# Twelve single w_qkv transfers, no GpSimd sums of the exponentials, and new orders, takers and banks in an attention and ternary FFN block

## What was changed

w_qkv comes in twelve transfers of one 128x512 chunk where there were eight (four of one chunk, four of two). No half is in `SUMMED`, so the `pre` sums (three on POOL, one on DVE) are gone and `den` of half 0 takes both tiles' exponentials, as half 1 did. All five lists have new orders: which engine takes a step changes (a `round` of w1 goes from DVE to ACT), the step `mean 0` of w1 stands between the maxima, tile 1 goes ahead of tile 0 from the projection on, and all banks are dealt anew. `h_base` counts the semaphore of the h chain by the new order of the tiles. The number of `w_int` slots, the sizes of the steps and the arithmetic of the rest stay.

```diff
-QKV_UNITS = [(0, 0, 1), (0, 1, 2), (0, 2, 3), (0, 3, 4), (1, 0, 2), (1, 2, 4), (2, 0, 2), (2, 2, 4)]
+QKV_UNITS = [(0, 0, 1), (0, 1, 2), (0, 2, 3), (0, 3, 4), (1, 0, 1), (1, 1, 2), (1, 2, 3), (1, 3, 4), (2, 0, 1), (2, 1, 2),
+             (2, 2, 3), (2, 3, 4)]
 
 W2_PIECES = [(0, 3), (3, 6), (6, 9), (9, 11)]
 
-SUMMED = (0,)
+SUMMED = ()
 
 PARTS = [(0, 0, 512), (0, 512, 512), (0, 1024, 384), (1, 0, 512), (1, 512, 512), (1, 1024, 256), (1, 1280, 128)]
 
 
 ORDER_TEXT = {
     "sp": """
-        load_x 0 / load_x 1 / load_emb 0 / load_emb 1 / load_qkv 0 / load_emb 2 / load_emb 3 / load_qkv 1 / load_qkv 2
-        load_qkv 3 / load_qkv 4 / load_qkv 5 / load_ffn 2 / load_ffn 1 / load_qkv 7 / load_ffn 3 / load_qkv 6
-        load_ffn 5 / load_out 0 / load_ffn 4 / load_ffn 6 / load_ffn 7 / load_ffn 0 / load_ffn 8 / load_ffn 11
-        load_ffn 9 / load_ffn 10 / store 1 / store 0 / store 3 / store 2
+        load_x 1 / load_emb 3 / load_x 0 / load_emb 0 / load_qkv 3 / load_emb 2 / load_qkv 0 / load_qkv 2 / load_emb 1
+        load_qkv 4 / load_qkv 1 / load_ffn 3 / load_qkv 6 / load_qkv 7 / load_qkv 5 / load_qkv 10 / load_ffn 0
+        load_ffn 6 / load_qkv 8 / load_ffn 2 / load_qkv 9 / load_qkv 11 / load_ffn 1 / load_out 0 / load_ffn 5
+        load_ffn 4 / load_ffn 7 / load_ffn 9 / load_ffn 10 / load_ffn 8 / load_ffn 11 / store 2 / store 3 / store 1
+        store 0
     """,
     "pool": """
-        w_hi 0 / w_lo 0 / x_lo 0 / w_hi 1 / w_hi 2 / w_lo 2 / w_lo 3 / w_hi 5 / w_lo 5 / w_hi 7 / w_lo 7 / w_hi 6
-        w_lo 6 / eye 1 / eye 0 / eye 3 / wo_hi 0 / eye 2 / wo_lo 0 / wo_hi 2 / wo_hi 3 / wo_lo 1 / wo_lo 2 / pre 1
-        pre 3 / pre 0 / round 3 / round 0 / round 7 / round 2 / round 4 / o_lo 0 / round 5 / o_lo 1 / round 6 / round 8
-        round 10 / round 9
+        w_hi 3 / w_lo 3 / w_lo 0 / x_lo 0 / w_lo 2 / w_hi 1 / x_lo 1 / w_hi 6 / w_lo 4 / w_lo 7 / w_hi 10 / w_lo 10
+        w_hi 8 / w_lo 8 / w_hi 9 / w_lo 9 / w_lo 11 / round 2 / round 3 / eye 1 / round 0 / wo_hi 1 / eye 2 / wo_hi 0
+        wo_hi 3 / wo_lo 0 / round 6 / wo_lo 3 / round 5 / wo_lo 2 / round 7 / round 4 / o_lo 1 / o_lo 2 / o_lo 0
+        round 8 / round 11 / round 10
     """,
     "act": """
...
-        square 0 / rs_qk 0 / w_abs 1 / square 3 / square 2 / keep_qk 0 / rs_qk 1 / w_abs 3 / keep_qk 3 / w_abs 5
-        keep_qk 2 / wo_hi 1 / keep_v 1 / keep_m 0 / keep_v 0 / w_abs 4 / w_abs 6 / exp 5 / exp 7 / exp 4 / exp 6 / exp 1
-        exp 3 / exp 2 / exp 0 / exp 9 / exp 11 / exp 8 / w_abs 8 / exp 10 / exp 13 / exp 12 / exp 15 / exp 14 / w_abs 9
-        o_hi 0 / clip 1 / table 0 / o_hi 2 / w_abs 10 / clip 2 / round_y 0 / keep_y 0 / round 11 / silu 0 / round_y 1
-        silu 2 / clip 10 / keep_y 1 / silu 1 / clip 9 / silu 3 / silu 4 / round_h 2 / round_h 0 / bf_h 2 / round_h 1
...
+        square 0 / w_hi 5 / rs_qk 0 / w_abs 0 / square 2 / square 3 / w_abs 6 / rs_qk 1 / w_abs 2 / w_hi 11 / keep_qk 2
+        w_abs 1 / keep_v 1 / keep_qk 3 / keep_v 0 / round 1 / keep_m 0 / w_abs 5 / w_abs 4 / exp 2 / exp 0 / w_abs 7
+        exp 5 / exp 6 / exp 3 / exp 4 / exp 7 / exp 1 / exp 12 / exp 15 / clip 6 / exp 14 / exp 13 / exp 10 / exp 9
+        exp 8 / exp 11 / clip 0 / table 0 / o_hi 1 / clip 5 / clip 4 / o_hi 0 / w_abs 11 / round_y 1 / round 9
...
     "dve": """
...
-        max 13 / max 12 / wo_lo 3 / keep_m 1 / w_abs 7 / w_abs 0 / pre 2 / mean 1 / mean 0 / round 1 / w_abs 11 / clip 3
-        turn_d 0 / clip 0 / scale_o 0 / clip 7 / scale_o 1 / turn_d 1 / clip 4 / scale_o 2 / scale_o 3 / o_hi 1 / o_lo 2
-        o_hi 3 / clip 5 / o_lo 3 / y_scale 0 / y_more 0 / bf_y 0 / mean 2 / clip 6 / y_scale 1 / clip 11 / clip 8
...
+        norm 3 / norm 2 / max 3 / max 0 / max 1 / max 2 / max 7 / max 4 / mean 0 / max 5 / max 6 / max 12 / max 14
+        max 15 / max 13 / max 9 / max 8 / max 10 / clip 2 / clip 1 / eye 0 / eye 3 / max 11 / wo_lo 1 / keep_m 1
+        mean 1 / w_abs 9 / w_abs 10 / turn_d 0 / wo_hi 2 / clip 3 / w_abs 8 / scale_o 1 / scale_o 0 / turn_d 1
+        scale_o 3 / scale_o 2 / o_hi 3 / clip 7 / o_lo 3 / o_hi 2 / y_scale 1 / y_more 1 / bf_y 1 / mean 2 / keep_y 1
+        y_scale 0 / y_more 0 / clip 8 / clip 9 / mul 5 / mul 3 / hmax 5 / hmax 3 / keep_y 0 / mul 4 / hmax 4 / mul 6
...
     "pe": """
...
-        turn_qk 3 / qa 17 / qa 19 / smax 0 / turn_qk 2 / qb 18 / qb 19 / qa 16 / qb 22 / smax 2 / qb 17 / turn_m 0
-        qa 18 / qb 16 / smax 3 / st 1 / turn_m 1 / st 0 / st 2 / total 1 / pv 1 / total 0 / pv 0 / st 3 / den 0 / den 2
-        pv 2 / den 3 / pv 3 / ph 0 / ph 1 / pl 1 / pl 0 / ph 3 / ph 2 / pl 3 / pl 2 / ph 4 / pl 6 / pl 7 / ph 7 / ph 6
-        ph 5 / total 2 / turn_y 0 / pl 5 / pl 4 / gate_up 0 / gate_up 5 / gate_up 4 / gate_up 1 / turn_y 1 / gate_up 2
-        gate_up 3 / gate_up 6 / gate_up 8 / gate_up 7 / gate_up 9 / gate_up 10 / gate_up 12 / turn_h 2 / gate_up 11
-        gate_up 13 / turn_h 0 / out 2 / turn_h 1 / out 0 / out 1 / turn_h 6 / turn_h 5 / turn_h 3 / turn_h 4 / out 6
...
+        qa 19 / turn_qk 2 / qa 23 / qa 22 / smax 1 / qb 19 / qb 23 / turn_qk 3 / total 0 / qb 18 / qb 22 / qa 18
+        smax 3 / turn_m 0 / smax 2 / st 0 / st 1 / turn_m 1 / total 1 / st 3 / den 1 / den 0 / st 2 / pv 1 / den 3
+        pv 0 / den 2 / pv 2 / pv 3 / ph 4 / ph 5 / pl 4 / pl 5 / ph 7 / ph 6 / pl 6 / pl 7 / ph 3 / ph 0 / ph 1 / pl 3
+        pl 1 / pl 0 / total 2 / ph 2 / turn_y 1 / pl 2 / gate_up 11 / gate_up 10 / gate_up 6 / gate_up 7 / gate_up 8
+        turn_y 0 / gate_up 9 / gate_up 12 / gate_up 13 / gate_up 2 / gate_up 3 / gate_up 0 / gate_up 1 / gate_up 4
+        turn_h 4 / gate_up 5 / turn_h 3 / turn_h 5 / out 4 / out 5 / out 3 / turn_h 6 / turn_h 1 / turn_h 0 / out 6
+        turn_h 2 / out 1 / out 2 / out 0
...
-    "emb": [0, 1, 0, 3], "sum_e": [0, 1, 0, 3], "turn_x": [0, 3, 2, 4], "qkv": [5, 1, 4, 3, 5, 2],
-    "turn_qk": [5, 1, 7, 4], "smax": [4, 1, 0, 3, 1, 0, 6, 7, 3, 7, 4, 6, 0, 2, 6, 1],
-    "st": [4, 2, 1, 6, 3, 4, 5, 7, 5, 3, 0, 7, 7, 6, 3, 1], "turn_m": [0, 0], "pv": [2, 7], "den": [5, 0],
-    "proj": [2, 7], "total": [4, 6, 2], "turn_y": [0, 5], "gate_up": [0, 0, 7, 0, 5, 2, 5, 0, 7, 7, 5, 3, 0, 7],
-    "turn_h": [5, 7, 2, 3, 0, 5, 7], "out": [2, 7],
+    "emb": [1, 1, 3, 0], "sum_e": [1, 1, 3, 0], "turn_x": [0, 2, 1, 0], "qkv": [5, 4, 2, 1, 3, 4],
+    "turn_qk": [0, 5, 2, 6], "smax": [0, 5, 6, 7, 2, 0, 7, 1, 6, 0, 3, 5, 6, 2, 4, 1],
+    "st": [2, 1, 4, 7, 4, 3, 6, 0, 5, 2, 1, 4, 2, 6, 3, 5], "turn_m": [7, 5], "pv": [7, 4], "den": [0, 6],
+    "proj": [4, 7], "total": [5, 2, 6], "turn_y": [7, 7], "gate_up": [5, 7, 7, 2, 2, 6, 5, 2, 6, 2, 6, 7, 6, 5],
+    "turn_h": [6, 7, 2, 2, 5, 7, 2], "out": [7, 5],
 }
 
 
@@ -381,8 +384,12 @@
 
             return sorted([k for k in range(len(PARTS)) if PARTS[k][0] == t], key=lambda k: count("dve", "hmax", k))
 
+        def h_base(t):
+
+            return sum(H_CHAIN[j] for j in of("dve", "h_scale")[0:count("dve", "h_scale", t) - 1])
+
         def h_scaled(t):
-            return sum(H_CHAIN[0:t + 1])
+            return h_base(t) + H_CHAIN[t]
 
 
         first_w2 = next(k for name, k in ORDER["sp"] if name == "load_ffn" and k >= 8)
@@ -1058,7 +1065,7 @@
                 elif name == "h_pre":
 
                     first, second, *more = parts_of(k)[:-1]
-                    base = sum(H_CHAIN[0:k])
+                    base = h_base(k)
                     dve.wait_ge(h_reduced, count("dve", "hmax", second))
                     dve.wait_ge(y_low, 4 * count("dve", "y_more", k))
                     dve.scalar_tensor_tensor(out=h_pre[:, 0, k:k + 1], in0=h_part[:, first:first + 1],
@@ -1072,7 +1079,7 @@
                            .then_inc(h_chain, 1)
                 elif name == "h_scale":
                     last = parts_of(k)[-1]
-                    base = sum(H_CHAIN[0:k]) + len(parts_of(k)) - 2
+                    base = h_base(k) + len(parts_of(k)) - 2
                     col = slice(k, k + 1)
                     dve.wait_ge(h_reduced, count("dve", "hmax", last))
                     dve.wait_ge(h_chain, base)
```

More of the change, by code:

```diff
@@ L44 @@
+        wo_hi 3 / wo_lo 0 / round 6 / wo_lo 3 / round 5 / wo_lo 2 / round 7 / round 4 / o_lo 1 / o_lo 2 / o_lo 0
+        round 8 / round 11 / round 10
     """,
     "act": """
-        square_x 0 / rs_x 0 / keep_e 0 / mod_x 0 / keep_e 2 / keep_e 3 / x_hi 2 / w_hi 3 / mod_x 3 / x_hi 3 / square 1
-        square 0 / rs_qk 0 / w_abs 1 / square 3 / square 2 / keep_qk 0 / rs_qk 1 / w_abs 3 / keep_qk 3 / w_abs 5
-        keep_qk 2 / wo_hi 1 / keep_v 1 / keep_m 0 / keep_v 0 / w_abs 4 / w_abs 6 / exp 5 / exp 7 / exp 4 / exp 6 / exp 1
@@ L49 @@
-        exp 3 / exp 2 / exp 0 / exp 9 / exp 11 / exp 8 / w_abs 8 / exp 10 / exp 13 / exp 12 / exp 15 / exp 14 / w_abs 9
-        o_hi 0 / clip 1 / table 0 / o_hi 2 / w_abs 10 / clip 2 / round_y 0 / keep_y 0 / round 11 / silu 0 / round_y 1
-        silu 2 / clip 10 / keep_y 1 / silu 1 / clip 9 / silu 3 / silu 4 / round_h 2 / round_h 0 / bf_h 2 / round_h 1
```

(43 more changed lines are left out.)

## The program it belongs to

```python
def rms(x, g): return x * rsqrt(mean(x*x, -1) + 1e-6) * g
scale, shift = split(emb @ W_emb + b_emb, 2)
xn = rms(x, g_norm) * (1 + scale) + shift
q, k, v = heads(xn @ W_qkv)                  # 16 heads of 32
o = softmax(rms(q, g_q) @ rms(k, g_k).T * 32**-0.5) @ v
y = o + o @ W_out                            # 256 x 512
def aq(x): s = 127 / clip(max(abs(x), -1), 1e-5); return clip(round(x*s), -128, 127) / s
def wq(w): s = 1 / clip(mean(abs(w)), 1e-5);      return clip(round(w*s), -1, 1) / s
h = silu(aq(y) @ wq(w1).T) * (aq(y) @ wq(w3).T)   # 256 x 1408
out = x + aq(h) @ wq(w2).T
```

## Baseline

| | before |
|---|---|
| median of 2 runs | 100.55 us (99.68 to 101.42) |
| the profiled execution's own time | 97.71 us |
| its span, slowest core (all cores) | 95.8 us (93.9 to 95.8) |
| PE / DVE / ACT / POOL busy | 77% / 75% / 54% / 51% |
| chain that ended last | PE 46%, DVE 20%, POOL 9%, issue 9%, DMA 7%, ACT 4% |
| loaded and stored | 16.18 MB, mean 169 GB/s |

### Profiler output for the unedited kernel

The page is one execution under the profiler, slowest core; times in us unless marked ns, Lnnn a source line. Parts: engine busy times, 40 slices in busy tenths (PEclk is TensorE's granted clock), DMA queues, the critical chain, the costliest instruction groups (busy, mean ns, idle before and its releaser), DMA issues.

```text
span 95.8 us, 1787 instructions; the slowest of 8 cores (93.9 to 95.8 us)
## 1 busy us (share of the span) xinstructions
PE 73.5 (77%) x556; PEld 48.0 (50%) x558; DVE 72.3 (75%) x156; ACT 52.1 (54%) x90; POOL 48.6 (51%) x45
## 2 busy tenths in 40 slices
PE   0002799999699599999929999617999779898960
PEld 0000475587388377765717565213777434374520
DVE  3260129628999999687989989999963998898960
ACT  5320121044057564664996999285931979999300
POOL 4000067749579937929001999999660893000000
PEclk9999999999999999999999999997558999999999
DMA  2889989999999999930198960000000000000033
GB/s 56 234 255 280 288 320 343 326 348 321 352 373 321 325 329 336 330 141 21 41 372 225 326 250 0 7 0 0 0 0 0 3 0 0 0 3 0 7 109 109
DMA packets 4617, 16.18 MB, mean 169 GB/s; under 512 B 512, under 2 KB 1152, under 8 KB 4480
## 3 DMA queue, kind: packets, MB, share of 16 engines
q1 hardware_dynamic: 4464, 15.99, 51.6%
q10 hardware_dynamic: 144, 0.07, 0.3%
HBM read 15.54 MB, written 0.52 MB: 168 GB/s over the span
## 4 chain that ended last, share of the span: by engine, by line
PE 46%; DVE 20%; POOL 9%; issue 9%; DMA 7%; ACT 4%; DVEq 1%; SPq 1%; ACTq 0%; POOLq 0%
DMA emb_sb<-in_w_emb 7%; POOL w_int L466 6%; PE bank L812 5%; PE bank L685 5%; PE bank L629 4%; PE bank L709 3%; PE bank L653 3%; PE bank L763 3%; PE bank L639 3%; POOL probs_sum L454 3%; PE bank L659 3%; PE bank L758 3%; PE bank L655 3%; DVE h_f L1050 3%; DVE x_lo L885 2%
## 5 line engine op out<-in xcount | busy, mean ns | idle before, releaser
L466 POOL TENSOR_SCALAR w_int<-w_raw,w_scale 128x1408 int16<-128x1408 f32 (+1 forms) x10 | 17.3, 1742 | 4.5 <-DVE w_scale L1006 3.1
L430 POOL TENSOR_TENSOR w_qkv_lo<-w_qkv_raw,w_qkv_hi 128x512 fp32r<-128x512 f32 (+1 forms) x6 | 11.1, 1847 | 2.3 <-ACT w_qkv_hi L506 1.8
L426 POOL TENSOR_SCALAR w_qkv_hi<-w_qkv_raw 128x512 fp32r<-128x512 f32 (+1 forms) x6 | 5.5, 911 | 12.7 <-DMA w_qkv_raw<-in_w_qkv 12.6
L549 ACT ACTIVATE junk<-w_raw 128x1408 int8<-128x1408 f32 (+1 forms) x8 | 11.4, 1421 | 0.0
L963 DVE TENSOR_REDUCE top<-bank 128x2 f32<-128x512 f32 x16 | 9.9, 683 | 1.9 <-PE bank L685 1.9
L629 PE MATMUL bank<-emb_sb,pack_sb 128*32 128x256 f32 x32 | 4.3, 633 | 9.0 <-DMA emb_sb<-in_w_emb 9.0
L655 PE MATMUL bank<-w_qkv_hi,x_lo 128*128 128x512 f32 x24 | 10.0, 417 | 0.9 <-DVE x_lo L885 0.9
L790 PE MATMUL bank<-w_raw,y_t 128*128 128x512 bf16 (+3 forms) x55 | 10.0, 332 | 0.8 <-DVE w_raw L1016 0.5
L653 PE MATMUL bank<-w_qkv_hi,x_hi 128*128 128x512 f32 x24 | 10.5, 436 | 0.0
L540 ACT ACTIVATE probs_t<-bank 128x512 f32<-128x512 f32 x16 | 8.2, 611 | 0.9 <-PE bank L718 0.9
L659 PE MATMUL bank<-w_qkv_lo,x_hi 128*128 128x512 f32 x24 | 8.7, 426 | 0.0
(11 more groups left out here) (130 smaller groups left out, 171.9 us busy)
## 6 DMA issues: line engine op xcount, KB each, us to landing
w_raw<-in_w SPq DMA_DIRECT2D x8, 704.0 KB, 21.9
w_raw<-in_w SPq DMA_DIRECT2D x3, 768.0 KB, 9.2
emb_sb<-in_w_emb SPq DMA_DIRECT2D x4, 512.0 KB, 9.4
w_qkv_raw<-in_w_qkv SPq DMA_DIRECT2D x4, 512.0 KB, 15.1
w_qkv_raw<-in_w_qkv SPq DMA_DIRECT2D x4, 256.0 KB, 11.2
wout_raw<-in_w_out SPq DMA_DIRECT2D x1, 1024.0 KB, 22.4
x_in<-in_x SPq DMA_DIRECT2D x2, 256.0 KB, 3.0
w_raw<-in_w SPq DMA_DIRECT2D x1, 512.0 KB, 7.4
```

What stands on the lines that cost most here:

```text
L430: pool.tensor_tensor(unit(w_qkv_lo, k), unit(w_qkv_raw, k), unit(w_qkv_hi, k).bitcast(F32), ALU.subtract)\
L466: pool.tensor_scalar(int_piece(k), flat(src), w_scale[:, m:m + 1], 0.0, ALU.mult, ALU.add)\
L549: act.activation(junk[:, n % 2, 0:flat(src).shape[1]], flat(src), ACT.Abs, accum_out=abs_part[:, k:k + 1]).then_inc(READY[name]["act"], 1)
```

## A guess before measuring

Arriving weights, then nearly full PE and DVE, bound it to about 50 us; from 50 to 75 us, granted PE clock and waits on GpSimd and DVE. Gains 3 + 2 - 1.5 = 3.5 us: 97.0 us, from 94.0 to 100.3.

## Timing with the edit

The edit saved 6.2% of the run time.

The kernel after takes 91.59 us (median of 11 runs, 90.61 to 92.46), the one before 99.45 us (median of 10 runs, 97.08 to 101.42): a ratio of 0.938, 95% interval 0.930 to 0.946. So the medians lie further apart (7.9 us) than the ratio says. The profiled executions took 97.71 and 91.76 us.

What follows compares the result with a forecast made beforehand.

Steps and rivals of the forecast that it cites:

- the gap ahead of the projection: First projection matmul on PE, idling 3.00 us for the scaled heads; about 3 us of the gap were to go.
- GpSimd's relief: w1's scale made among the maxima, three roundings of about 1.75 us moved into idle time; roundings end 6 to 8 us earlier.
- The gain put at 3 us: Gap on PE before the projection: earlier GpSimd roundings remove about 3 us; PE's own work of the heads remains.
- The clock, put at 2 us: Projection after PE's gap, clock 0.59 for 8 us: if the shorter gap lets the clock hold, another 2 us come back.
- new orders on the engines that are full from 34 to 50 us: Engines nearly full from 34 to 50 us: new orders may lose 1 to 1.5 us.
- part of the sums: Four sums taken out (4.19 us on GpSimd, one on DVE), eight short matmuls added, about 1.05 us.
- The last phase: From 80 to 96 us: keeps its work, PE busy 9.33 of 10 us; turning the tiles round is neutral.
- The transfers: Twelve smaller transfers let the first products start slightly sooner, against 4 more issues; nothing counted.

## Afterwards

### Why the time fell by more than was forecast

The main cause of the gain: in the stage from the row maxima to the first projected tile, the queues of DVE and GpSimd (their lists of steps, done in order), not PE's work, set the end, and the change took work out of both. The stretch from the first row maximum to the end went from 57.6 to 51.4 us (median of the profiled cores). 4.5 us of that are queue time and 1.7 us the clock, by the kernel before with spare matmuls in PE's gap: in its one core with the clock at 1.00 the stretch still took 55.9 us. A pause of 4.2 us on DVE in the new kernel cost 4.3 us, 3.9 with the clock held. On top of these 6.2 us, the slowest core of an execution no longer falls so far behind the others, which makes 7.9 us between the medians.

- **That the gap ahead of the projection closes, and that GpSimd's relief does it: right.** PE idled 3.00 us there before and works through now. GpSimd's last rounding of w1 and w3 ends at 62.7 us and not at 71.5, 8.8 us earlier, where 6 to 8 were forecast. With the scale of w1 made late again, and the sums still out, the kernel took 97.59 us instead of 91.59.
- **The gain put at 3 us, PE's idle time: the step that was too small.** It measured 4.5 us. The idle time of the waiting engine isn't the length of the queue that it waits for. Before, PE waited once more after its first four matmuls (0.56 us), and DVE worked almost without pause from 53.7 to 69.7 us. Read from DVE's queue: ahead of the first transposition a sum of exponentials (1.71 us), a rounding (0.95), a sum of |w| (1.21) and a clip (0.53) are gone, 4.4 us. Two clips (1.01 together) moved forward to 49 us and steps of the output weights take some 2 us of that back, and DVE idles 1.3 us less (1.2 for 2.4). Three clips of the stretch behind it went to ACT, which had worked 3.49 us from 60 to 66; given back to DVE, they made it 94.93 us instead of 91.59.
- **The clock, put at 2 us: right in kind and nearly in size.** It was 1.7 us of the median stretch and 2.4 of the longest, and 1.2 us of the time between the two kernels with the pause. It isn't the main cause: with the clock held through PE's gap in the kernel before, the median core's span was still 93.9 us, against 94.5 without and 87.9 in the new kernel. The sizes rest on one core at full clock; the time of that run (ratio 0.993, interval 0.977 to 1.009) can't settle them.
- **A loss of 1 to 1.5 us from new orders on the engines that are full from 34 to 50 us: it was there, but it didn't reach the end.** The row maxima take 12.6 to 12.9 us from the first to the last in the new kernel and 11.4 to 11.8 before, some 1.1 to 1.5 us more, as DVE does other steps among them. By the first transposed sums DVE's queue had made up for it: from the first maximum to there it became 3.6 us shorter (21.67 to 18.04). That one sum leaves DVE was stated, but priced as part of the sums, not on DVE's queue. In place of 3 + 2 - 1.5 = 3.5 us the profiled runs show 4.5 + 1.7 = 6.2.
- **The sums alone:** out of the kernel before, they shorten the stretch by 2.5 us, of which 0.8 is left against the core with the clock held, and the time by 1.5 (98.56 against 100.09 us). GpSimd then idles 9.79 us for the scale of w1. So the parts need each other, and their prices don't add: taken back one at a time, the clips cost 3.3 us, the early scale of w1 6.0 and the sums 6.5 (up to 1.9 of it a bad placement), together twice the 7.9 of the whole.
- **The last phase, counted as nothing: right.** With the tiles turned round it went from 20.9 to 20.5 us.
- **The transfers, counted as nothing: open.** The first row maximum comes 0.66 us later in the slowest core and 0.56 earlier in the median one. But in 19 of 26 executions of the kernel before some core ends over 2.5 us behind the median core, and in none of 12 of the new one (16 of 20 in the two kernels made from the old one, 5 of 26 in the six made from the new one). Three such cores are in traces: where DVE and GpSimd split two-chunk pieces of w_qkv at the same moment, DVE's subtraction takes 1.95 to 2.09 us instead of 1.23, and the first row maximum comes at 40.6 to 41.9 us instead of 36 to 38. The twelve single transfers and the new order of the front were not run by themselves, so which of them ends this isn't shown.
- **The level:** the forecast started from 100.55 us, the median of 2 runs; over 10 runs the old kernel took 99.45. That is 1.1 us of the miss of 5.4 (97.0 against 91.6), the size of the gain 2.7 (6.2 - 3.5); the rest, 7.9 - 6.2 = 1.7 us, fits the late cores, which the forecast didn't have and which the ratio of 0.938 leaves out as well (it compares 97.4 with 91.4 us).

### What to carry to other kernels

When the busiest unit waits for a handover, price the change on the queue of the engine that hands over: add up every step that stands there ahead of the handover, before and after. Steps of weights (sums of |w|, roundings, clips) belong on whichever engine idles at that moment, or earlier; here ACT idled 2.5 of 6 us beside a DVE without pause. Early inputs and emptied queues are worth less alone: the freed engine idles until the value that it needs (here a mean) is early as well. And where the slowest core is the time, look at how far it lies behind the median core, in more executions than the profiled one.

### What the runs showed of the hardware

A clip of 128x1408 from int16 to bf16 on DVE took 0.48 to 0.53 us while GpSimd was idle or between two steps, and 1.36 to 1.73 us when a rounding was already under way on GpSimd. Where the two began within 0.1 us of each other (59.79 and 59.87 us in core 0 of the kernel with three clips given back to DVE) the clip took 0.51 us and the rounding 1.82 instead of 1.44. In the slowest core of that kernel both long clips ended 0.4 us after the rounding did (60.97 after 60.59, 62.95 after 62.58). A cast of 128x256 from f32 to fp32r took 0.28 us in after and 0.87 and 0.82 us before, beside GpSimd. Row maxima out of PSUM took 0.68 us in either kernel. The Trainium skill, "SBUF — State Buffer", section "Who interferes with whom", has it that copies, casts and tensor-scalar steps of DVE in their two-port modes take a port pair shared with GpSimd, and that whoever issues second fully blocks; these clips, which end a fixed 0.4 us behind GpSimd's rounding, agree. So two clips on DVE's queue of the kernel before cost some 1.8 us more than their own length (1.44 + 1.43 - 2 x 0.53), a price that no row of idle time shows.
